# FFN rounding steps placed one to two chunks ahead, chain copies of ScalarE reordered, transfers of the passage in another order

**Profiler page.** One profiled execution on the slowest core, in us unless ns is written; L12 is line 12 of the kernel. 1 busy time (PEld: TensorE's weight loads), 2 busy tenths in 40 slices (PEclk: granted clock), 3 DMA queues, 4 the chain that ended last, 5 costly groups with the idle time before them and its releaser, 6 DMA issues.

```text
span 1562.9 us, 32966 instructions; the slowest of 8 cores (1547.4 to 1562.9 us)
## 1 busy us (share of the span) xinstructions
PE 1146.0 (73%) x9982; PEld 619.3 (40%) x10096; DVE 939.9 (60%) x2404; ACT 837.5 (54%) x2307; POOL 992.8 (64%) x882
## 2 busy tenths in 40 slices
PE   0468888788889715778787787877878778778752
PEld 0234444444444413345344444444444444444420
DVE  1335776777565303546767767767776776776752
ACT  0146656655666604445656565665665666556632
POOL 6103435544423354856988888898898898889522
PEclk9879999999999955575878788797787898878876
DMA  9945434543534397957566757658567675765000
GB/s 153 173 94 179 149 135 158 172 131 118 183 115 151 132 208 168 189 122 156 120 146 155 166 127 183 146 151 174 139 155 169 147 168 133 179 148 114 29 27 27
DMA packets 184692, 222.34 MB, mean 142 GB/s; under 512 B 86819, under 2 KB 107587, under 8 KB 184522
## 3 DMA queue, kind: packets, MB, share of 16 engines
q1 hardware_dynamic: 176570, 207.61, 52.4%
q0 software_dynamic: 7952, 12.62, 5.3%
HBM read 168.49 MB, written 63.96 MB: 149 GB/s over the span
## 4 chain that ended last, share of the span: by engine, by line
PE 42%; DVE 17%; issue 15%; POOL 13%; ACT 5%; DMA 4%; SPq 2%; another core or an unknown queue 1%; POOLq 0%; DVEq 0%; ACTq 0%
PE bank L743 12%; PE bank L925 6%; PE bank L1006 5%; DMA w_v<-Wv 3%; PE bank L948 3%; PE bank L915 3%; POOL ya L692 2%; POOL ya L690 2%; DVE p_ L1578 2%; DVE p_ L1568 2%; PE bank L904 2%; PE bank L978 2%; PE bank L769 2%; DVE p_ L1572 2%; DVE bank L1574 1%
## 5 line engine op out<-in xcount | busy, mean ns | idle before, releaser
L925 PE MATMUL bank<-bd,utc 64*64 64x64 f32 (+3 forms) x1280 | 158.7, 330 | 80.7 <-ACT utc L1219 56.7
L1243 ACT ACTIVATE bd<-ad,hm 128x96 f32<-128x96 f32 (+1 forms) x512 | 183.4, 418 | 39.1 <-DMA sqk<-qm_ 39.1
L1568 DVE TENSOR_TENSOR p_<-tx_,bank 128x128 f32<-128x128 f32 x256 | 72.2, 282 | 218.2 <-PE bank L925 158.4
L569 POOL TENSOR_TENSOR kd_<-kh_,gneg_ 128x1024 f32<-128x1024 bf16 x16 | 30.4, 1902 | 248.4 <-PE bank L769 193.1
L1219 ACT COPY utc<-bank 64x128 f32<-64x128 f32 x224 | 57.9, 258 | 204.9 <-PE bank L915 204.9
L915 PE MATMUL bank<-idf,u_ 128*64 128x128 f32 x224 | 75.7, 338 | 116.6 <-DVE u_ L1581 77.9
L668 POOL TENSOR_TENSOR pd<-are,tx_ 128x512 f32<-128x512 f32 (+2 forms) x96 | 155.5, 1619 | 0.0
L925 PEld LDWEIGHTS bank<-bd,utc 128*64 128x64 f32 (+1 forms) x1280 | 86.0, 168 | 173.7 <-issue 171.7
L948 PE MATMUL bank<-wo_,idb 128*128 128x512 bf16 x297 | 121.8, 474 | 1.7 <-issue 1.7
L674 POOL TENSOR_TENSOR tx_<-tx_,pd 128x256 f32<-128x256 f32 x96 | 104.1, 1084 | 13.8
L1229 ACT COPY u_<-bank 128x32 f32<-128x32 f32 x224 | 41.8, 187 | 108.9 <-DVE p_ L1578 102.5
(11 more groups left out here) (196 smaller groups left out, 3089.0 us busy)
## 6 DMA issues: line engine op xcount, KB each, us to landing
are<-sdc SPq DMA_DIRECT2D x64, 1024.0 KB, 13.7
x_<-x SPq DMA_DIRECT2D x16, 512.0 KB, 6.3
sk<-k_ SPq DMA_DIRECT2D x16, 512.0 KB, 6.3
skt<-kt_ SPq DMA_DIRECT2D x16, 512.0 KB, 2.9
sqt<-qt_ SPq DMA_DIRECT2D x16, 512.0 KB, 3.6
sa<-am_ SPq DMA_DIRECT2D x16, 512.0 KB, 4.2
sqk<-qm_ SPq DMA_DIRECT2D x16, 512.0 KB, 5.3
lkt<-skt SPq DMA_DIRECT2D x32, 256.0 KB, 15.0
```

What stands on the lines that cost most here:

```text
L925: mm = e.matmul(r[h2 * 64:(h2 + 1) * 64, :, lo * 8:hi * 8], s_utc[0:k1, u0 + h2 * 64:u0 + (h2 + 1) * 64], bd[:, h2, :, (lo - 1) * 8:(hi - ...
L1243: block = e.activation(out=bd[:, :, hp], in_=ad, func=AF.Copy, scale=s_hm[:, hp:hp + 1])
L1568: first = e.tensor_tensor(p1, sq4(t3, 0), row4(r3[:, :, 0:4]), ALU.mult)
```

**Starting point.**

| | us |
|---|---|
| median of 3 runs | 1572.82 |
| lowest run | 1570.2 |
| profiled execution, its own time | 1564.45 |
| span of its slowest core (core 2) | 1562.9 |
| TensorE busy | 1146.0 (73%) |
| GpSimd (POOL) busy | 992.8 (64%) |
| VectorE (DVE) busy | 939.9 (60%) |
| ScalarE (ACT) busy | 837.5 (54%) |

**Task.**

```python
def _L0_attn_ref(x, Wq, Wk, Wv, Wg, Wb, Wa, dt_bias, A_log, norm_w, Wo, bo):
    q, k, v, gate = (x @ Wq.T), (x @ Wk.T), (x @ Wv.T), (x @ Wg.T)      # per head
    beta = sigmoid(x @ Wb.T)
    alpha = exp(-exp(A_log) * softplus(x @ Wa.T + dt_bias))
    q = q / norm(q) / sqrt(DH); k = k / norm(k)
    def step(S, inp):                                   # over the 2048 tokens
        S = S * a_t
        kv_mem = einsum('bhd,bhde->bhe', k_t, S)
        S = S + k_t[..., :, None] * ((v_t - kv_mem) * beta_t)[..., None, :]
        y_t = einsum('bhd,bhde->bhe', q_t, S)
        return (S, y_t)
    return (_rmsnorm(ys, norm_w) * silu(gate)) @ Wo.T + bo

def _L0_ffn_ref(x, weight, bias):
    # both operands in blocks of 32, each with its scale, rounded to an fp6 (e2m3) grid
    return mx(x) @ mx(weight).T + bias

x = x + _layernorm(_L0_attn_ref(_layernorm(x), ...))
x = x + _layernorm(_L0_ffn_ref(_layernorm(x), ...))
```

**Modification.** In the passage, the 16 block stores of the last pair but one come before that pair's last two waits, and the loads of window 1 come behind the stores of the last pair. GpSimd clears all of `s_tx` at once, before the first inverses. In the second stage, VectorE's block maximum, reciprocal, exponent with magic number, and product with the scale move from slots 5, 6, 7/8 and 10 to 4, 5, 6 and 8; the statistics of the FFN's layer norm move from slot 4 to 5. GpSimd rounds ahead of the residual and of the next inverses, no longer amid them. ScalarE's copies of the turned tiles (`cte`, `xde`) move from behind chunks 4 and 11 into chunks 5 and 12, between the two copies that the chain needs of it, and TensorE's first matmul with such a tile comes one part later. In the pairs past the last window, VectorE keeps slot 8 behind slot 11.

```diff
@@ sync
+        def blocks(j):
+            for w2 in range(2):
+                for c in range(NC):
...
+                    e.dma_start(out=dst, in_=s_am[...]...).then_inc(*tick("dc", j, 16))
...
                 load_ad(0)
                 load_qt(0)
-                load_wide(1)
-                load_ad(1)
-                load_kt(1)
-                load_qt(1)
-                load_v(1)
...
                 e.dma_start(out=d_a[j], in_=s_am[:]).then_inc(*tick("st_a", j, 16))
                 e.dma_start(out=d_qk[j], in_=s_qm[:]).then_inc(*tick("st_qk", j, 16))
+            if i == NPAIR:
+                load_wide(1)
+                load_ad(1)
+                load_kt(1)
+                load_qt(1)
+                load_v(1)
+            if i == NPAIR - 1:
+                blocks(j)
...
                 e.wait_ge(*at("gn", i))
                 e.dma_start(out=d_g[i], in_=s_g[:]).then_inc(*tick("st_g", i, 16))
-            if i > 0:
-                (the same 16 stores)
+            if i > 0 and i != NPAIR - 1:
+                blocks(j)
@@ gpsimd
-        e.memset(s_tx[:, 0:3072], 0.0).then_inc(*tick("txz", 0))
+        e.memset(s_tx[:], 0.0).then_inc(*tick("txz", 0))
...
-            if between is not None:
-                round_r(between)
             e.wait_ge(*d6)
...
         inverses(0)
-        e.memset(s_tx[:, 3072:6144], 0.0).then_inc(*tick("txz", 1))
-        e.wait_ge(*at("txz", 1))
         inverses(1)
         for q in range(NPAIR + 3):
             if 1 <= q < NPAIR:
                 inverses(2 * q + 1)
             if 2 <= q <= NPAIR + 1:
                 round_v(q - 2)
+            if 2 <= q <= NPAIR + 1:
+                round_r(q - 2)
             if q >= 3:
                 residual2(q - 3)
-            rounded = q - 2 if 2 <= q <= NPAIR + 1 else None
             if 2 * q + 2 < NW:
-                inverses(2 * q + 2, rounded)
-            elif rounded is not None:
-                round_r(rounded)
+                inverses(2 * q + 2)
@@ tensor
+        FIRST = ((0, 0), (0, 1), (1, 4))
...
-                if slot in (5, 8) and part == 0:
+                if (slot, part) in ((5, 1), (8, 0)):
...
-                    dense(p, s_wo, "wof", 0, 0, *EARLY[part])
+                    dense(p, s_wo, "wof", 0, 0, *FIRST[part])
...
-                if slot in (12, 14) and part == 0:
+                if (slot, part) in ((12, 1), (14, 0)):
...
-                    dense(p, s_wf, "ff", 32, 0, *EARLY[part])
+                    dense(p, s_wf, "ff", 32, 0, *FIRST[part])
@@ scalar
+        def mid(q, slot):
+            if 1 <= q <= NPAIR and slot == 5:
+                e.wait_ge(*at("ctf", q - 1))
+                e.copy(s_ct[:]..., as_bf(P_SU)...).then_inc(*tick("cte", q - 1))
+            if q >= 3 and slot == 6:
+                rstd("gst", 62, "grs", q - 3)
+            if 2 <= q <= NPAIR + 1 and slot == 12:
+                e.wait_ge(*at("xdf", q - 2))
+                e.copy(s_ct[:], as_bf(P_SU)).then_inc(*tick("xde", q - 2))
...
                 keep_half(w, c)
+                mid(q, slot)
                 if c < 7:
                     evict_u(w, c)
...
(the three pieces leave post, where they stood in slots 4, 5 and 11)
@@ vector
-                if slot == 5:
+                if slot == 4:
                     e.wait_ge(*at("xnf", p))
                     e.tensor_reduce(... op=ALU.max, apply_absolute_value=True).then_inc(*tick("amx", p))
-                if slot == 6:
+                if slot == 5:
                     e.wait_ge(*at("amx", p))
...
-                if slot == 7:
-                    e.wait_ge(*at("pv", p))
-                    if p >= 1:
-                        e.wait_ge(*at("pr", (p - 1, 1)))
-                    exps[0] = exponent(s_mg[:], s_ya[:])
                 if slot == 8:
-                    magic(s_mg[:], exps[0]).then_inc(*tick("mg", p))
-                if slot == 10:
                     e.wait_ge(*at("pr", (p, 1)))
...
-                if slot == 4:
+                if slot == 5:
                     e.wait_ge(*at("ffr", (p, 1)))
                     stats(48, (s_ff[:, 0:512], s_ff[:, 512:1024]), "gst", p)
                 if slot == 6:
                     shift(62, "grs", "gnm", p)
+            if 2 <= q <= NPAIR + 1 and slot == 6:
+                p = q - 2
+                e.wait_ge(*at("pv", p))
+                if p >= 1:
+                    e.wait_ge(*at("pr", (p - 1, 1)))
+                magic(s_mg[:], exponent(s_mg[:], s_ya[:])).then_inc(*tick("mg", p))
...
         for q in range(NPAIR, NPAIR + 3):
-            for slot in range(16):
+            for slot in (*range(8), 9, 10, 11, 8, *range(12, 16)):
                 post(q, slot)
```

More of the change, by code:

```diff
@@ L404, in store @@
                         ).then_inc(*tick("outs", p, 16))
+        def blocks(j):
+            for w2 in range(2):
+                for c in range(NC):
+                    dst = bass.AP(d_dc.tensor, ((2 * j + w2) * H * NC + c) * 64,
+                                  [[8, 8], [NC * 64, H], [1, 8]])
+                    r0 = w2 * 64 + c * 8
+                    e.dma_start(out=dst, in_=s_am[r0:r0 + 8, :].rearrange(
+                        "s (h t) -> s h t", h=H)[:, :, c * 8:c * 8 + 8]).then_inc(*tick("dc", j, 16))
         for i in range(NPAIR + 1):
@@ L605, in own, with inverses @@
             return sem["pl"], steps[0]
-        def inverses(w, between=None):
+        def inverses(w):
             b = w % 2
@@ L1267, in rstd @@
                          ).then_inc(*tick(names, key))
+        def mid(q, slot):
+            if 1 <= q <= NPAIR and slot == 5:
+                e.wait_ge(*at("ctf", q - 1))
+                e.copy(s_ct[:].rearrange("p (f w t) -> p w f t", f=NP, w=2),
+                       as_bf(P_SU).rearrange("p (w f t) -> p w f t", f=NP, w=2)).then_inc(*tick("cte", q - 1))
+            if q >= 3 and slot == 6:
[3 more added lines that the diff above has]
+                e.copy(s_ct[:], as_bf(P_SU)).then_inc(*tick("xde", q - 2))
         def post(q, slot):
@@ L1301, in post @@
                              scale=s_sm[:, 94:95], bias=s_sm[:, 95:96]).then_inc(*tick("xnf", p2))
[L1302 to L1305, removed]
             if q >= 3:
-                if slot == 5:
-                    rstd("gst", 62, "grs", q - 3)
                 if slot == 6:
@@ L1324, in post @@
             if 2 <= q <= NPAIR + 1:
-                if slot == 11:
-                    e.wait_ge(*at("xdf", q - 2))
-                    e.copy(s_ct[:], as_bf(P_SU)).then_inc(*tick("xde", q - 2))
                 if slot == 14:
@@ L1597, in shift @@
                             ).then_inc(*tick(name, p))
-        exps = [None]
         def post(q, slot):
```

**Forecast.** It took SyncE's issuing to bound the passage, and VectorE's chain, waiting for GpSimd's rounding, the second stage. 14 us from the passage and 22 us from 14 pairs make 36 us: 1537 us, range 1522 to 1557.

**After the run.** Change in run time: -0.64%.

The changed kernel took 1563.33 us in the median against 1573.57 us before; the ratio is 0.9936 with a 95% interval of 0.991 to 0.9963, so 0.64% faster, some 10 us. Some executions, of several of the kernels, run in a slower state of the chip; the ratios and all means over executions leave them out. The profiled execution took 1566.36 us (slowest core 1564.8, mean of the eight cores 1553.3; before 1562.9 and 1555.7). The two profiled executions lie closer together than the medians, so they show where time went and came from, not the whole of the difference. The mean of the eight cores was 1548.0 us over five executions of the changed kernel.

A forecast was written before the change was run, and what follows sets the result against it.

The forecast's parts named there:

- the passage: Between the stages: stores 15.5 us sooner, all beginning some 5 us sooner; not all 20 us won, counted at 14.
- the gain per pair: Second stage: 1.6 us less per pair of 56.5 us, over 14 pairs 22 us.
- VectorE's and GpSimd's part: Second stage, slot 10: VectorE's 1.38 us wait for rounding goes; its 1.60 us product falls into slot 8.
- ScalarE's part: Second stage: ScalarE's copies, moved behind the copy that TensorE waits for, give a few tenths of a us.
- the stores go out sooner, so the second stage starts sooner: Passage: last stores, ahead of window 1's loads, go out 15.5 us sooner; their end starts the second stage.
- The rival that was named for a slower kernel: Slot 6: VectorE waits for GpSimd's late product, some 4 us per pair, 1615 us; slower by over 2% 0.04.

**Why the prediction was wrong.**

The prediction was 1537 us, 36 us less than before; measured were 10 us less. The direction was right. Of the sum's terms the passage was far too large, the gain per pair held for VectorE's and GpSimd's part alone, ScalarE's part had the wrong sign, and TensorE's clock was not in it.

**The main cause, in the profiled executions: of the 11.8 us by which the second stage started sooner, 1.8 us were left three pairs later, because the loads that its window 2 needs were issued 73.9 us after the first stage, before the change and after it. And of 1.5 us that VectorE's and GpSimd's new order won per pair, 0.1 us was left: ScalarE's and TensorE's new order took 0.9 us of it, and long pairs, in which TensorE's clock came back late, took another 0.5 us.**

*The passage, counted at 14 us.* The step "the stores go out sooner, so the second stage starts sooner" holds: window 0 starts 11.8 us sooner after the end of the first stage. The step that failed is that this time stays won. SyncE issues its transfers one after the other, and between the loads of window 0 and those of window 2 it has hardly a free moment: on one core of the changed kernel it was issuing for 72.5 of 74.9 us. An earlier window 0 then only waits longer for window 2: windows 0 and 1 took 67.2 us in place of 59.7. With the passage's part of the change alone these loads went out 4.8 us sooner, 6.2 of 13.3 us were left after three pairs, and the kernel was 0.3% faster, about 5 us, which is not clear of no gain. With the loads of window 2 issued ahead of other loads of that queue, 15 us sooner, windows 0 and 1 took 61.9 us and the kernel was 7 us faster than the changed one, with intervals that overlap at their ends. The prediction stopped its chain at the first inverses and did not ask which transfer the next window waits for.

*VectorE's and GpSimd's order, counted at 1.6 us per pair with ScalarE's few tenths.* This was about right, and it is hidden in the result. In the changed kernel with TensorE's and ScalarE's programs put back, four pairs in five took 54.75 us against 56.27 before, 1.5 us less. Slot 10, where VectorE had waited 1.38 us for GpSimd's rounding and then multiplied, fell from 4.46 to 3.33 us on average, and TensorE is now busy for 97% of it.

*ScalarE's and TensorE's order, counted as "a few tenths" of gain.* This has the wrong sign. With both programs as before, comparable pairs were 0.9 us shorter than in the changed kernel (54.75 against 55.66), and with five extra matmuls in both kernels, where long pairs hardly occur, the mean pair was 0.9 us shorter too (54.23 against 55.17). Without the extra matmuls the gain does not reach the time: more long pairs eat it, and the ratios 0.9913 and 0.9936 have overlapping intervals. A third of the 0.9 us is slot 6: ScalarE's `rstd` now stands amid its chain copies, VectorE's next piece waits 0.36 us for it, and the two magic-number steps behind come later. The largest part is slot 13, 0.48 us, one slot behind the later FFN matmuls and the copy of the turned tile. It is tied to the clock: at 2.4 GHz throughout the slot takes 2.69 us in either order, at 1.2 GHz 3.80 in the new one and 3.30 in the old. Which of the two moved pieces makes that difference was not taken apart.

*TensorE's clock, not in the sum.* A pair spends some 20 us at 1.2 GHz on average, before and after. Before the change, the clock came back to 2.4 GHz in slot 6 or 7 in nearly all of 96 pairs, and none was long. In the changed kernel 9 of 96 were, in eight of them because it came back only in slot 10, and these pairs took 61.0 us and not 55.7: 9 times 5.4 over 96 is 0.5 us per pair, nearly all of the 0.6 that the other pairs won. The same second stage had 4 such pairs in the kernel with the loads of window 2 moved ahead, so this share varies. With TensorE and ScalarE as before there were 19 such pairs in 96, of 59.7 us. That the clock is the cause, and no wait that merely goes with it, is shown by five extra matmuls in the first window of each pair, whose output is not read: they only add work, and with them the kernel that has TensorE and ScalarE otherwise as before was 22 us faster, at 1530.98 us and without a long pair. In the changed kernel they brought about 8 us, within the noise, and 1.0 us less per pair.

*The two halves together.* With only the second stage changed the kernel took as long as before (ratio 0.9994, 0.9961 to 1.0028), though the mean of its eight cores fell by 5.4 us. The time is that of the slowest core, and that one stood 13.5 us above the mean in place of 9.1; in the changed kernel it was 13.0. That long pairs, which fall unevenly on the cores, make this spread is likely but not shown.

*Open.* What decides in a given pair whether the clock rises in slot 7 or in slot 10 was not settled, nor why there were more such pairs without the change of TensorE and ScalarE than with it. The counts and pair times come from one profiled execution of each kernel. The rival that was named for a slower kernel, VectorE waiting in slot 6 for GpSimd's product, did not come about: in none of the 128 products did VectorE wait for it, and in the median the product was done 1.2 us before VectorE took it up.

**What to carry to other kernels.**

When a transfer is moved ahead in a queue that hardly idles, follow the queue on to the next transfer that something waits for: what counts is when that one is issued, and here the change's order issued it at most 5 us sooner. Before a saving per iteration is multiplied, see from the trace at which of TensorE's two clock levels each stretch runs: a new order can be free at one level and cost time at the other, as in slot 13, a late rise can cost several times the saving, and matmuls without a use can be cheaper than the idle time. Where the time is that of the slowest core, look at the mean of the cores as well: an order that is better on average and more uneven may gain nothing.

**What the runs showed that was not expected.**

Matmuls that nobody reads made the kernel faster: five more per pair, 1554.53 to 1530.98 us (by ratio to the kernel before, 0.9913 to 0.9771), with TensorE busy 43.73 us in a pair of 54.09 and 44.87 in one of 54.73 without them. And the passage is set by SyncE's queue: from the end of the first stage to the load of window 2 it took 73.9 us before and 69 to 74 us in the kernels with the new order, and the sixteen small block stores of one pair alone took 13.8 of them on one core, while the DMA engines were busy for about half of the time (0.52 of it from 580 to 600 us, and 1.03, that is all of it, in the 20 us before). Whether issuing or bandwidth limits the stretches where the DMA engines are full was not tested.
